# GpSimd without drains, LN1 statistics and LN1 rows at another place of the period

## What was changed

It does five things.

1. On GpSimd every drain between dependent instructions (in rstd, ahead of DbS, in the chain of the decay gkf, gkh, gkl) becomes an increment of a semaphore and a wait for it.
2. VectorE takes the LN1 statistics of the tile after the next (m) at the end of its period instead of ahead of gate_in g0. GpSimd's root for LN1 moves from the end of the period to behind DbS of the next one.
3. ScalarE copies raw of the kv group ahead of the LN1 normalization, and SyncE issues the kv taps ahead of the LN1 transpose.
4. GpSimd's LN1 bias addition moves behind the decay's chain (gkf to Rl).
5. At the start: lora products ahead of the first statistics, fewer constants waited for early, and the loads of wqT wait for the first transpose instead of for the last of ffn_WT; its second half has a semaphore of its own.

```diff
         def dve_program(e):
-            e.wait_ge(ldc, 16 * NLDC)
-            e.wait_ge(s_negA, 1)
-            e.tensor_scalar_mul(out=bgrow[:, 8:12], ...)
-            e.tensor_scalar_mul(out=rms[:, :], ...)
             e.memset(Sdec[:, :, :], 0.0)
...
-            (first bn_stats, drain, bn_aggr of LN1: now behind the two lora loops)
...
+            (the waits for ldc and s_negA and the two tensor_scalar_mul: now behind wf)
@@ VectorE, period
                 if live(q):
                     s_level(q, 5)
-                if live(m) and m > 0:          # bn_stats x2, stats("1", m)
...
                 if live(a):
                     gate_in("g1", a, 1)
+                if live(m) and m > 0:          # bn_stats x2, stats("1", m)
@@ ScalarE, period
-                if live(n1):
-                    normalize("1", n1)
                 if live(a):
                     if a >= 2:
                         e.wait_ge(s_halo, upto(a - 2))
                     raw_of("kv", a)
+                if live(n1):
+                    normalize("1", n1)
                 if live(q):
                     ee_of(q, 0)
@@ GpSimd
             e.wait_ge(s_set, 1)
+            e.wait_ge(ldc, 16 * NLDC)
             def rstd(k, n):
                 e.wait_ge(s_mv[k], upto(n))
                 e.wait_ge(s_hb[k], upto(n - 1))
-                e.tensor_scalar(out=rs[k][:, 0:1], in0=mv[k][:, 1:2], scalar1=1e-5, scalar2=None, op0=Alu.add)
-                e.drain()
-                e.tensor_tensor(out=rs[k][:, 1:2], in0=rs[k][:, 0:1], in1=cst[:, 1:2], op=Alu.pow)
-                e.drain()
+                e.tensor_scalar(out=rs[k][:, 0:1], in0=mv[k][:, 1:2], scalar1=1e-5, scalar2=None,
+                                op0=Alu.add).then_inc(s_var[k], 1)
+                e.wait_ge(s_var[k], 2 * n + 1)
+                e.tensor_tensor(out=rs[k][:, 1:2], in0=rs[k][:, 0:1], in1=cst[:, 1:2],
+                                op=Alu.pow).then_inc(s_var[k], 1)
+                e.wait_ge(s_var[k], 2 * n + 2)
                 e.tensor_scalar(out=rs[k][:, 2:3], in0=mv[k][:, 0:1], scalar1=rs[k][:, 1:2], scalar2=-1.0,
                                 op0=Alu.mult, op1=Alu.mult).then_inc(s_rs[k], 1)
@@ GpSimd, period
-                    e.tensor_tensor(out=bm[:, :, :], ...)
-                    e.drain()
+                    e.tensor_tensor(out=bm[:, :, :], ...).then_inc(s_bm, 1)
+                    e.wait_ge(s_bm, q + 1)
                     e.tensor_tensor(out=DbS[:, :, :], in0=bm[:, :, :], in1=Dm[:, :, :], op=Alu.mult).then_inc(s_DbS, 1)
+                if live(n1) and n1 > 0:
+                    rstd("1", n1)
+                if live(q):
                     e.tensor_tensor(out=ik[:, :], ...).then_inc(s_ik, 1)
...
                     gate_of(q, 1)
-                if live(n1):
-                    if n1 == 0:
-                        e.wait_ge(s_bias, 1)
-                    add_bias("1", n1)
                 if live(a):
                     e.wait_ge(s_zs, upto(a))
...                                            # gkf, gkh, gkl, Rh, Rl: drains become s_gkf, s_gkh, s_gk
+                if live(n1):
+                    if n1 == 0:
+                        e.wait_ge(s_bias, 1)
+                    add_bias("1", n1)
...
-                if live(m):
+                if m == 0:
                     rstd("1", m)
                 if p == -2:
                     e.wait_ge(ldwf[3], 16)
                     weights("wbgT", wbg, ldkv, 8, 0, 8)
                     weights("wkvT", wkv, ldkv, 512, 0, 512)
-                    e.wait_ge(ldwf[7], 16)
+                    e.wait_ge(s_hT["1"], 16)
                     weights("wqT", wq, ldq, C, 0, 512)
-                    weights("wqT", wq, ldq, C, 512, 512)
+                    weights("wqT", wq, ldq1, C, 512, 512)
                     e.wait_ge(s_wf, 16)
                     weights("wgT", wg, ldg, C, 0, C)
@@ SyncE: ident and cw move behind ffn_WT, biasb and xr[1]; in a period
+                if live(a):
+                    ...
+                    taps("kv", a)
                 if live(n1):
                     ...
                     e.dma_start_transpose(out=hT["1"][:, :, :], in_=hb["1"][:, :]).then_inc(s_hT["1"], 16)
-                if live(a):
-                    ...
-                    taps("kv", a)
```

More of the change, by code:

```diff
@@ L234, in build_program @@
         s_set = sem("s_set")
+        s_var = {k: sem("s_var" + k) for k in "123"}
+        s_bm, s_gkf, s_gkh, s_row = [sem(n) for n in ("s_bm", "s_gkf", "s_gkh", "s_row")]
         s_bias = sem("s_bias")
         ldb = sem("ldb")
+        ldq1 = sem("ldq1")
         ldwf = [sem(f"ldwf{i}") for i in range(8)]
@@ L282, in build_program @@
         stage2 = wg[:, :].bitcast(F32)
-        NLDC = 5
-        NLDM = 8
+        NLDC = 3
+        NLDM = 10
         FIRST = {"kv": 8, "q0": 0, "q1": 4}
@@ L569, in pe_program @@
                     if a == 0:
-                        e.wait_ge(ldq, 32)
+                        e.wait_ge(ldq1, 16)
                     feature_major("q1", a, wq, C, 4)
@@ L634, in dve_program @@
         def dve_program(e):
-            e.wait_ge(ldc, 16 * NLDC)
-            e.wait_ge(s_negA, 1)
-            e.tensor_scalar_mul(out=bgrow[:, 8:12], in0=bgrow[:, 8:12], scalar1=-1.0)
-            e.tensor_scalar_mul(out=rms[:, :], in0=rms[:, :], scalar1=RMS_SCALE)
             e.memset(Sdec[:, :, :], 0.0)
@@ L642, in dve_program @@
             e.drain().then_inc(s_set, 1)
-            e.wait_ge(ldx[0], 16)
-            for nh in range(2):
-                e.bn_stats(out=st["1"][:, nh * 6:(nh + 1) * 6], in_=xr[0][:, nh * 512:(nh + 1) * 512])
-            e.drain()
-            e.bn_aggr(out=mv["1"][:, :], in_=st["1"][:, :]).then_inc(s_mv["1"], 1)
             for nh in range(2):
@@ L656, in dve_program @@
                 e.drain().then_inc(s_lt, 1)
+            e.wait_ge(ldx[0], 16)
+            for nh in range(2):
+                e.bn_stats(out=st["1"][:, nh * 6:(nh + 1) * 6], in_=xr[0][:, nh * 512:(nh + 1) * 512])
+            e.drain()
+            e.bn_aggr(out=mv["1"][:, :], in_=st["1"][:, :]).then_inc(s_mv["1"], 1)
             for cb in range(8):
@@ L665, in dve_program @@
                                            op0=Alu.mult, op1=Alu.add).then_inc(s_wf, 1)
+            e.wait_ge(ldc, 16 * NLDC)
+            e.wait_ge(s_negA, 1)
+            e.tensor_scalar_mul(out=bgrow[:, 8:12], in0=bgrow[:, 8:12], scalar1=-1.0)
+            e.tensor_scalar_mul(out=rms[:, :], in0=rms[:, :], scalar1=RMS_SCALE)
             e.wait_ge(ldb, 16)
@@ L788, in dve_program @@
                     s_level(q, 5)
-                if live(m) and m > 0:
[L790 to L798, removed]
                 if live(a):
@@ L813, in dve_program @@
                     gate_in("g1", a, 1)
+                if live(m) and m > 0:
+                    e.wait_ge(ldx[m % XB], 16 * (m // XB + 1))
+                    for nh in range(2):
+                        e.bn_stats(out=st["1"][:, nh * 6:(nh + 1) * 6], in_=xr[m % XB][:, nh * 512:(nh + 1) * 512])
+                    stats("1", m)
+                if p == -1:
+                    e.wait_ge(ldm, 16 * NLDM)
+                    e.tensor_tensor(out=dg[:, :, :], in0=id2[:, :].unsqueeze(1).broadcast_to((128, 48, 64)),
+                                    in1=cw[:, :].unsqueeze(2).broadcast_to((128, 48, 64)), op=Alu.mult)
+                    e.drain().then_inc(s_init, 1)
         def act_program(e):
@@ L981, in gp_program @@
                     e.wait_ge(s_b, upto(q))
-                    e.tensor_tensor(out=bm[:, :, :], in0=over_heads(maskN[:, :]), in1=hh(bb[q % 2][:, :]), op=Alu.mult)
-                    e.drain()
+                    e.tensor_tensor(out=bm[:, :, :], in0=over_heads(maskN[:, :]), in1=hh(bb[q % 2][:, :]),
+                                    op=Alu.mult).then_inc(s_bm, 1)
+                    e.wait_ge(s_bm, q + 1)
                     e.tensor_tensor(out=DbS[:, :, :], in0=bm[:, :, :], in1=Dm[:, :, :], op=Alu.mult).then_inc(s_DbS, 1)
+                if live(n1) and n1 > 0:
+                    rstd("1", n1)
+                if live(q):
                     e.tensor_tensor(out=ik[:, :], in0=ssq[:, :],
@@ L997, in gp_program @@
                     e.wait_ge(s_pb, upto(a - 1))
[L998 to L1001, removed]
+                    e.tensor_tensor(out=gkf[:, :], in0=zs[:, 0:4], in1=bgrow[:, 8:12],
+                                    op=Alu.mult).then_inc(s_gkf, 1)
+                    e.wait_ge(s_gkf, a + 1)
+                    e.tensor_copy(out=gkh[:, :], in_=gkf[:, :]).then_inc(s_gkh, 1)
+                    e.wait_ge(s_gkh, a + 1)
                     e.tensor_tensor(out=gkl[:, :], in0=gkf[:, :], in1=gkh[:, :], op=Alu.subtract).then_inc(s_gk, 1)
-                    e.drain()
+                    e.wait_ge(s_gk, a + 1)
                     if a == 0:
@@ L1075, in sp_program @@
                 e.dma_start(out=st_, in_=dr["ffn_WT"][cb * 128:(cb + 1) * 128, :]).then_inc(ldwf[cb], 16)
-                if cb == 1:
```

(10 more changed lines are left out.)

## The program it belongs to

```python
# x: (8, 8192, 1024), float32
x = x + 0.5 * ffn(layernorm(x))      # LN1, "f1": matmul with W + LoRA product, plus bias b
x = x + attn(layernorm(x))           # LN2
x = x + 0.5 * ffn(layernorm(x))      # LN3, "f2": the same weights

def ffn(h):
    return h @ W + b + h @ (up_aux @ (lora_up @ (lora_down @ down_aux)))

def attn(x):                         # 16 query heads, 4 key/value heads of 64
    q, k, v = short_conv(x @ Wq.T), short_conv(x @ Wk.T), short_conv(x @ Wv.T)   # 4 taps
    beta = sigmoid(x @ Wbeta.T + b_beta)
    g = silu(x @ Wgate.T)
    gk = -exp(A_log) * softplus(x @ Wgk.T + dt_bias)
    q, k = l2norm(q), l2norm(k)
    # over time, for each head:
    #   S = S * exp(gk_t);  S = S + beta_t * k_t (v_t - k_t S);  o_t = q_t S / 8
    o = rmsnorm(o) * rms_w
    return (o * g) @ Wproj.T
```

## Where the time went without the edit

| what | value |
|---|---|
| time, median (lowest, highest) of the runs | 2080.98 us (2078.78, 2276.67) |
| profiled execution: time, span of its slowest core | 2078.84 us, 2077.3 us |
| TensorE busy | 1909.1 us, 92% |
| GpSimd, VectorE, ScalarE busy | 1477.0, 1361.0, 1140.5 us |
| stretch 0 to 50 us: TensorE busy, DMA share | 17.14 us, 1.04 |
| stretch 50 to 100 us: TensorE busy, DMA share | 21.85 us, 0.51 |
| stretch 100 to 150 us: TensorE busy | 27.59 us |
| stretch 1000 to 1030.6 us: TensorE busy, granted clock | 28.83 us, 1.00 |
| first transpose hT<-hb, issued at 22.84 us | 16.26 us to its landing |
| issue of the load of wgT; of wpT | 35.37 us; 96.97 us |
| bn_stats L792, two, at 1007.20 us; bn_aggr behind them at 1008.62 us | 1.28 us; 0.21 us |
| zs L754 at 1021.27 us; bias addition L966 at 1021.05 us | 2.15 us; 2.35 us |

### Profiler output for the unedited kernel

One profiled execution on the slowest core, in us unless ns is written; L12 is line 12 of the kernel. 1 busy time (PEld: TensorE's weight loads), 2 busy tenths in 40 slices (PEclk: granted clock), 3 DMA queues, 4 the chain that ended last, 5 costly groups with the idle time before them and its releaser, 6 DMA issues.

```text
span 2077.3 us, 84360 instructions; the slowest of 8 cores (2065.5 to 2077.3 us)
## 1 busy us (share of the span) xinstructions
PE 1909.1 (92%) x30868; PEld 1314.5 (63%) x30868; DVE 1361.0 (66%) x2843; ACT 1140.5 (55%) x2178; POOL 1477.0 (71%) x2125
## 2 busy tenths in 40 slices
PE   3469999999999999999999999999999999999985
PEld 0356666666666666666666666666666666666652
DVE  4136767676776767677676767766676767677653
ACT  0235555656555555555556555655655565655541
POOL 2256777777777777777777777777777777777752
PEclk9779999999999999999999999999999999999997
DMA  9542343344334334333433433333333334434311
GB/s 204 92 89 54 94 100 84 79 99 99 78 91 99 89 74 99 99 78 90 99 92 77 98 95 84 84 100 88 84 96 98 81 83 100 98 78 92 89 48 46
DMA packets 292802, 187.11 MB, mean 90 GB/s; under 512 B 220314, under 2 KB 272666, under 8 KB 292400
## 3 DMA queue, kind: packets, MB, share of 16 engines
q1 hardware_dynamic: 285792, 174.05, 35.3%
q0 software_dynamic: 6608, 7.67, 2.7%
HBM read 53.95 MB, written 33.55 MB: 42 GB/s over the span
## 4 chain that ended last, share of the span: by engine, by line
PE 55%; DVE 15%; issue 12%; DVEq 5%; DMA 4%; SPq 3%; ACT 3%; POOL 1%; POOLq 1%; ACTq 1%
PE D L322 20%; PE D L333 18%; DVEq L683 3%; DVE attn L726 2%; PE D L342 2%; DVE xr L679 2%; PE PP L411 2%; DVE st L684 2%; DMA tapB<-raw 2%; DVEq L671 2%; DVE og L804 2%; DVE gr L691 1%; DVE Sbd L710 1%; PE O L468 1%; DVE st L792 1%
## 5 line engine op out<-in xcount | busy, mean ns | idle before, releaser
L322 PE MATMUL D<-wf,hT 128*128 128x512 bf16 x2048 | 492.8, 384 | 14.7 <-DMA hT<-hb 14.7
L679 DVE TENSOR_TENSOR xr<-xr,D 128x512 f32<-128x512 f32 x384 | 261.0, 680 | 181.0 <-PE D L322 179.5
L322 PEld LDWEIGHTS D<-wf,hT 128*128 128x128 bf16 x2048 | 184.1, 98 | 224.3 <-issue 39.8
L966 POOL TENSOR_TENSOR xr<-xr,biasb 128x1024 f32<-128x1024 f32 x128 | 301.6, 2356 | 4.7 <-ACT hb L824 4.6
L824 ACT ACTIVATE hb<-xr,rs 128x1024 bf16<-128x1024 f32 x192 | 236.7, 1233 | 98.3 <-POOL rs L961 98.1
L333 PE MATMUL D<-hTa,wq 128*128 128x128 bf16 x4096 | 263.5, 220 | 0.0
L333 PE MATMUL D<-hTa,wg 128*128 128x128 bf16 x4096 | 253.9, 221 | 0.0
L333 PEld LDWEIGHTS D<-hTa,wg 128*128 128x128 bf16 x4096 | 232.0, 99 | 19.3 <-issue 12.9
L322 PE MATMUL D<-wp,og 128*128 128x512 bf16 x1024 | 243.3, 381 | 0.0
L333 PEld LDWEIGHTS D<-hTa,wq 128*128 128x128 bf16 x4096 | 239.8, 99 | 4.1
L754 DVE SCALAR_TENSOR_TENSOR zs<-z,zl 128x4 f32<-128x4 f32 x64 | 132.2, 2065 | 157.0 <-ACT zl L883 157.0
(11 more groups left out here) (153 smaller groups left out, 4117.4 us busy)
## 6 DMA issues: line engine op xcount, KB each, us to landing
xr<-x SPq DMA_DIRECT2D x64, 512.0 KB, 3.5
out<-xr SPq DMA_DIRECT2D x64, 512.0 KB, 2.9
tapA<-raw SPq DMA_DIRECT2D x192, 65.5 KB, 2.0
tapB<-raw SPq DMA_DIRECT2D x192, 65.5 KB, 2.1
tapA<-raw SPq DMA_DIRECT2D x192, 65.4 KB, 2.1
tapB<-raw SPq DMA_DIRECT2D x192, 65.4 KB, 2.1
wp<-ffn_WT SPq DMA_DIRECT2D x4, 512.0 KB, 10.6
wg<-ffn_WT SPq DMA_DIRECT2D x4, 512.0 KB, 12.6
```

The lines of the kernel that those rows point to most:

```text
L322: i = e.matmul(out=D[b][:, :], lhsT=act_T[:, cb, :], rhs=w[:, cb * C + nh * 512: cb * C + (nh + 1) * 512], start=(cb == 0), stop=(cb == 7))
L679: e.tensor_tensor(out=half, in0=half, in1=D[b][:, :], op=Alu.add).then_inc(s_dfree[b], 1)
L966: e.tensor_tensor(out=xr[n % XB][:, :], in0=xr[n % XB][:, :], in1=biasb[:, :], op=Alu.add).then_inc(s_xb[k], 1)
```

## Measured

The edit cost 0.77% of the run time.

| | before | after |
|---|---|---|
| time, median | 2080.98 us | 2099.62 us |
| ratio to before, 95% interval | | 1.0077 (1.0062 to 1.0092) |
| span of the profiled core | 2077.3 us | 2097.3 us |
| VectorE busy | 1361.0 us | 1236.0 us |
| GpSimd busy | 1477.0 us | 1480.2 us |

By the ratio the kernel is slower by 0.8%, some 16 us. The median lies inside the predicted range, 15.6 us above the predicted time. In some executions the cores of one die show a lower granted clock and take some per cent longer; the ratio leaves them out, the medians do not.

What follows compares the result with a forecast made beforehand. TensorE was taken to bound the steady state, some 30.5 us a period. From 2081 us, 27 us saved at the start and 30 us added over 61 periods gave 2084 us, range 2048 to 2112.

Steps and rivals of the forecast that it cites:

- The later statistics would make the root of LN1 late: Steady state: statistics on VectorE delay DbS by 0.4 us; the LN1 root follows it, scale ready at about 1019.9, not 1016.0.
- The stall ahead of EE, 0.5 to 0.8 us: Steady state: ScalarE normalizes 1.23 us ahead of copy EE, so TensorE waits 0.5 to 0.8 us a period.
- Some 0.2 us given back from drains and zs: Steady state: removed drains and a zs that no longer meets the bias addition offset some 0.2 us of the stall.
- +0.5 us in 61 periods: Steady state: TensorE's stall net of what drains and zs give back, +0.5 us a period, +30 us in all.
- Drains of GpSimd wait for its own loads: Start, GpSimd: a drain seems to wait for its own transfers; semaphores remove the holes of 17.58 and 15.67 us.
- 10 to 15 us credited to the first hole: Start: GpSimd's 17.58 us standstill between two steps of a reciprocal root goes, gaining 10 to 15 us.
- About 2 us for an earlier first transpose: Start: the first transpose, which took 16.26 us in company of streaming weights, comes earlier, gaining about 2 us.
- 12 to 15 us for the second hole: Start: GpSimd's 15.67 us standstill at a drain ahead of DbS goes, gaining 12 to 15 us.
- A shorter zs: Steady state: zs, 2.15 us beside GpSimd's bias addition, no longer meets it; with drains, some 0.2 us back.

## Afterwards

### Why the prediction was right in its sum of the periods and wrong at the start

**The main cause.** The kernel became slower because the changed order on ScalarE puts the LN1 normalization (1.24 us) ahead of the copy EE for which TensorE waits, while the statistics and the root of LN1, moved as well, let it begin only late. TensorE then waits 1.05 us in each period for EE, 34.8 us in the 1000 us between 500 and 1500, where the kernel before shows no such wait, and a period takes 0.47 us longer. With that one row moved behind EE, and all else of the change kept, the wait is 0.8 us in 1000 us and the kernel takes 2067.24 us, a ratio of 0.9917 to the kernel before, against 1.0077 with it: 1.6%, some 33 us.

**The later statistics would make the root of LN1 late: right.** The prediction took the time of two bn_stats and their aggregate, set it into VectorE's idle stretch ahead of the reciprocal, and followed the delay through DbS to the root. In the period that was looked at, the changed kernel's DbS starts at 1021.57 us and the root of LN1 ends at 1023.70, when ScalarE had already waited 0.78 us for it with its raw kv copy done.

**The stall ahead of EE, 0.5 to 0.8 us: right in kind, too small.** It measured 1.05 us a period. **Some 0.2 us given back from drains and zs: too small too.** 0.58 us a period of TensorE's other waits vanished, ahead of the matmuls of p_first, s_second and p_wk (lines L378, L476 and L436 of the kernel before). The greater part is a term that the prediction did not have: with the statistics late, VectorE's product attn is ready in time for p_first. That wait (7.7 to 10.8 us in 1000 on the eight cores before) stays away when the normalization is put behind EE, and is back with 6.2 to 9.8 us when statistics, root, normalization and transpose of LN1 are put back where they were. The wait ahead of s_second, 6.5 us or 0.2 us a period, vanished with the new place of the bias addition; with the drains alone replaced it stays. It is luck that the two misses cancel: +0.5 us in 61 periods was forecast as net, +0.47 us measured, 28 us against the 30 in the sum.

**Drains of GpSimd wait for its own loads: right.** With the drains of the kernel before replaced by semaphores, and nothing else of the change, both holes left GpSimd's timeline (17.58 and 15.67 us), and the kernel took 2076.49 us, ratio 0.9951.

**10 to 15 us credited to the first hole: wrong, and this is the step that failed.** The root is ready 12 us earlier and the transpose hTa is issued 12 us earlier, but its data arrive 1.0 us later, at 72.0 us. Beside a load of GpSimd issued ahead of it, this transpose landed only with the load. The changed kernel's trace shows it twice: hTa lands at 72.0 and wgT at 71.8; the first hT lands at 40.3 (24.23 + 16.1) and wkvT at 40.1 (23.08 + 17.0). With those loads held back until hTa had landed it took 3.1 us instead of 16.5. The prediction had the sign of it in the kernel before, where the first transpose took 16.26 us, and read it as a delay by company in general; that transpose landed at 39.1 us, where the load of wkvT ended at 20.88 + 16.8 = 37.7; the loads of wqT, issued behind the transpose, were then still under way. The drain and the transpose hang on the same event, and to remove one left the other: with the drains alone replaced the projections start 4.8 us earlier (66.59 against 71.36). **About 2 us for an earlier first transpose: wrong, and it costs the rest.** The change sends hT off 1.4 us later (24.23 against 22.84); it still lands with the load of wkvT, issued ahead of it; and GpSimd waits 16.86 us for it before it issues the loads of wqT. That puts wgT behind by 7.2 us (42.57 against 35.37), and hTa lands with wgT. So the projections start 1.0 us later than before (72.37). In the medians of the eight cores VectorE's first z instruction, just behind the first projection, starts at 71.8 us before, at 66.5 with the drains alone replaced and at 70.4 in the changed kernel. The order of these loads was not put back by itself.

By the page DMA: Bandwidth & Descriptors of the Trainium skill, section Queues, rings and completion order, each DMA engine goes round robin between its queues, packet by packet; by that rule a transpose would be slowed beside a load but could land well ahead of its end. The traces show both: two transposes of the changed kernel landed 0.2 and 0.3 us behind the end of the load, but with the loads of wqT and wgT held back the next transpose, issued behind wgT, landed 11.6 us ahead of wgT's end. Which mechanism holds the transposes is left open.

**12 to 15 us for the second hole: near in the number, and by luck.** By VectorE's z instruction, one a tile, the third tile came 11.6 us sooner after the second (33.4 us instead of 45.0), of which 2.2 us had been lost in the period ahead of it (26.6 instead of 24.4). But with the drains alone replaced, and the hole gone, it came only 5.0 us sooner (39.9 us): TensorE then stood 10.03 us for the taps, which SyncE had issued behind a transpose that landed with the load of wpT. In the changed kernel the kv taps go ahead of that transpose and the wait is 3.91 us; with the LN1 move undone it is 12.00 us. By these waits more than half of the gain comes from the order on SyncE, to which the prediction gave nothing; that order was not changed by itself. In all the start gave 9 us where 27 were forecast, 11.6 in the medians of the eight cores.

**A shorter zs: right, and worth little.** The instruction fell from a mean of 2065 ns to 199 once the bias addition no longer ran beside it, 119.5 us over 64 tiles, nearly all of the 125 us that VectorE's busy time fell by. With the LN1 move undone and the bias addition left at its new place a period took 30.09 us, before it was 30.18; the eight cores of that execution lie between 29.87 and 30.13 us. An estimate from the medians of the cores (30.02 against 30.10) is 0.1 us a period.

### What to carry to other kernels

Before a row is put ahead of another on an engine with a fixed order, ask which of the two the bottleneck waits for and when the inputs of the first are ready: 1.2 us of work that is off the path cost 0.5 us a tile because it stood ahead of a copy of 0.36 us that was on it. Where a hole ends with a load, a drain may be only one of those that wait for that load; look for what comes next on the path and whether it has been as slow beside another load. Copies for which the bottleneck waits were better issued ahead of such a transpose than behind it: 3.9 us of waiting against 10.0 and 12.0. And a stall of 1.05 us a period made the period 0.47 us longer: older small waits go with a change of order, so take their list before and after and net the stall against them.

### What the runs showed of the hardware

- A drain on GpSimd lasted until GpSimd's own load had landed: wgT issued at 35.37 us landed after 29.6 us, at 65.0, and the instruction behind the drain began at 65.31. A semaphore between the two dependent instructions instead cost 0.15 to 0.18 us, as much as a drain with no load in flight.
- A transposing DMA of SyncE took 3.1 us alone and 16.1 and 16.5 us beside a load of GpSimd, landing 0.2 and 0.3 us behind it, where the load had been issued first. It is no rule without exception: with the loads of wqT and wgT held back a transpose issued behind wgT landed after 15.8 us, 11.6 us ahead of it.
- Plain copies of SyncE issued ahead of a transpose, beside the load of wpT, took 6.5 to 7.7 us instead of 2.1. Issued behind a transpose that landed with the load, at 112.6 us, they landed from 112.9 us on, after 9.4 to 15.6 us (the kernel with the drains alone replaced).
- VectorE and GpSimd held each other up in both directions. zs, four elements wide, took 2.15 us beside GpSimd's bias addition of 2.35 us and 0.16 to 0.20 us otherwise; and GpSimd's last step of the root, 0.26 us elsewhere, took 3.47 us beside VectorE's dg of 3.33 us. The page SBUF — State Buffer of the Trainium skill, section SBUF: two separate sides, tells of one port pair that the two share under an exclusive lock: a VectorE instruction with two inputs in SBUF, or a GpSimd instruction that reads there, holds it for its whole length if it starts first. The trace agrees for zs, which starts 0.22 us behind the bias addition and ends with it, at 1023.4 us. In the other pair both end at 54.0 us, but GpSimd's step is recorded as starting first, at 50.58 against 50.67 us, and still is the one held up.
